# Two-layer adaLN kernel: layer-1 experts by masked tokens summed in PSUM, gates from modulation columns, folds moved, x loaded first

## The diff under test

Stage I now spreads the one-hot weights into a number: `number[:, j]` holds the row's expert index, and its product with the turned weights gives, in each of 128 rows, the chosen expert of each token. For each block and expert DVE compares that with e and multiplies hT (hm, two buffers); TensorE multiplies the masked tokens by the expert's weights and sums all eight and the bias in one PSUM bank. The gates come from the modulation columns; TensorE spreads them along the identity. Layer 0's folds run on DVE in stage A, layer 1's on GpSimd in stage F. c is loaded in rows and transposed, x in four parts, the first two right behind c, and gup behind most of layer 0's other loads. The table of times differs for B, C, E to I.

```diff
-            def experts(b, t, h, until):
-                half = E // 2
-                for u in range(t, t + 2):
-                    key = ("ffn", b, u, h)
-                    ps = take("W", key, until)
-                    filled(mm(ps, hT[:, cols(b, u)], ewg[:, b, h * half:(h + 1) * half, :]
-                              .rearrange("p e d -> p (e d)"), start=True, stop=True), key)
...
+                def spread(k):
+                    key, ring = ("expert", b, k), ("gate", "up")[k]
+                    ps = take(ring, key, 0.5 * (k + 1))
+                    for j in range(NQ):
+                        last = mm(ps[:, j * P:(j + 1) * P], number[:, j, :], wT[:, b, k, :], start=True, stop=True)
+                    filled(last, key)
...
+                    for t in range(TPB):
+                        last = mm(sums[k][:, t * P:(t + 1) * P], hm[:, i % 2, t * P:(t + 1) * P], ewg[:, b, e, :],
+                                  start=False, stop=(e == E - 1), skip_group_check=True)
...
+                yield 0.001, "gud", [("wT", 1, b)]
+                moved(pe, ("wT", 1, b))
+                spread(0)
+                spread(1)
+                pe.wait_ge(folded1, FOLD1[1])
+                start_sum(0)
+                for i, (k, e) in enumerate(steps_d):
+                    if i == E:
+                        yield (i + 1.1) / 18, "g", ()
+                        start_sum(1)
+                    else:
+                        yield (i + 1.1) / 18
+                    masked_step(i, k, e)
...
-                                ins = v.scalar_tensor_tensor(out=x, in0=ps[:, i * D:(i + 1) * D],
-                                                             scalar=wpad[:, b, u, h * half + i:h * half + i + 1], in1=x,
-                                                             op0=ALU.mult, op1=ALU.add)
...
+                    ins = v.scalar_tensor_tensor(out=hm[:, i % 2, :], in0=ps, scalar=float(e), in1=hT[:, bcols(b, k)],
+                                                 op0=ALU.is_equal, op1=ALU.mult)
...
+            def gates(l):
+                pe.wait_ge(gcol_ready, l + 1)
+                ps = take(("gate", "up")[l], ("gates", l), 0.9)
+                for h in range(2):
+                    for b in range(B):
+                        c = (h * B + b) * D
+                        last = mm(ps[:, c:c + D], gcol[:, l, 2, h, b:b + 1].broadcast_to([P, P]), ident[:, :],
                                   start=True, stop=True)
+                filled(last, ("gates", l))
...
+            def folds():
+                ps = ready(dve, ("gates", 0)).rearrange("p (h b d) -> p h b d", h=2, b=B)
+                for b in range(B):
+                    v.tensor_tensor(wout0g[:, b, :], wout0[:, :], ps[:, 0, b, :], ALU.mult).then_inc(folded, 1)
+                dve.wait_ge(down_in, 16 * (1 + NQ))
+                for b in range(B):
+                    for w in (downg, dbiasg):
+                        n = w.shape[2]
+                        ins = v.tensor_tensor(w[:, b], w[:, B - 1], ps[:, 1, b, :].unsqueeze(1).broadcast_to([P, n, D]),
+                                              ALU.mult)
...
                 yield from norm(0, b, 0.0, 0.03)
                 if b == 0:
-                    columns()
+                    columns(0)
+                    gate_columns(0)
                     prepare()
+                    columns(1)
+                    gate_columns(1)
+                    folds()
...
+            load_x(0)
+            sp.dma_start(downg[:, B - 1], a["L0_ffn_down_proj"].rearrange("e i h -> i e h")).then_inc(down_in, 16)
+            load_x(1)
             sp.dma_start(wr[:, :], a["L0_ffn_router_weight"].rearrange("e h -> h e"), allow_slow_non_contiguous=True).then_inc(moe_in, 16)
+            sp.wait_ge(consts, N_CONST)
+            for j in range(NQ):
+                sp.dma_start(dbiasg[Q * j:Q * j + E, B - 1, j, :], a["L0_ffn_down_bias"]).then_inc(down_in, 16)
```

More of the change, by code:

```diff
@@ L135, in adaln_two_layers @@
         psum = ctx.enter_context(nc.psum_tensor("psum", [P, 8, 512], F32))
-        RING = {"T": [0, 1], "M": [2, 3], "U": [4], "gate": [5], "up": [6], "down": [7], "W": [5, 6, 7]}
+        RING = {"T": [0, 1], "M": [2, 3], "U": [4], "gate": [5], "up": [6], "down": [7]}
         x_sb = sb("x_sb", [P, B * TB, D])
@@ L160, in adaln_two_layers @@
         modc1 = sb("modc1", [P, 2, 6, B])
-        gate = sb("gate", [P, 2 * B, 2, D])
+        gcol = sb("gcol", [P, 2, 3, 2, B])
+        gate1 = sb("gate1", [P, 2, B, D])
         gamma = sb("gamma", [P, 1])
@@ L270, in adaln_two_layers @@
         bank_freed = [sem(f"bank{i}_freed") for i in range(8)]
-        x_in = [sem(f"x_in{b}") for b in range(B)]
+        x_in = [[sem(f"x_in{b}{k}") for k in range(NBLK)] for b in range(B)]
+        down_in = sem("down_in")
         c_in = sem("c_in")
-        mod_in = sem("mod_in")
+        mod_in = [sem(f"mod_in{l}") for l in range(2)]
         w0_in = sem("w0_in")
@@ L312, in adaln_two_layers @@
         bo_added = sem("bo_added")
-        ffn_acc = sem("ffn_acc")
+        hm_ready = sem("hm_ready")
+        ffn_step = [sem(f"ffn_step{k}") for k in range(NBLK)]
         x_out = sem("x_out")
@@ L327, in adaln_two_layers @@
         uses, frees = [0] * 8, [0] * 8
-        RING_OF = {"T": "T", "M": "M", "U": "U", "g": "gate", "u": "up", "d": "down", "W": "W"}
+        RING_OF = {"T": "T", "M": "M", "U": "U", "g": "gate", "u": "up", "d": "down"}
         def next_banks(letters):
@@ L372, in adaln_two_layers @@
         steps_d = [(k, e) for k in range(NBLK) for e in range(E)]
[L373 to L376, removed]
+        N_CONST = 1 + NQ + 4 + 2 + 3 + 3 + 3 * NF + 4
+        FOLD = [B, 3 * B - 1]
+        FOLD1 = [2 * B, 4 * B]
+        DMAS_C, DMAS_W0, DMAS_MOE, DMAS_W1, DMAS_FFN1 = 2, 4, 5, 8, 9
         N_IDENT = 4
@@ L394, in setup @@
             def setup():
-                pe.wait_ge(mod_in, 16 * DMAS_MOD)
-                pe.wait_ge(silu_ready, 1)
-                ps = take("M", "modc", 0.0)
+                pe.wait_ge(c_in, 16 * DMAS_C)
+                pe.wait_ge(consts, N_IDENT)
+                ps = take("T", "c", 0.0)
+                filled(nc.tensor.transpose(ps[:, 0:2 * B], c_rows[:, :], ident[0:2 * B, 0:2 * B]), "c")
                 for l in range(2):
+                    ps = take("M", ("modc", l), 0.0)
+                    pe.wait_ge(mod_in[l], 16)
+                    moved(pe, "c")
                     for k in range(6):
-                        c = (l * 6 + k) * B
-                        last = mm(ps[:, c:c + B], wmod[:, l, k * D:(k + 1) * D], silu_c[:, l * B:(l + 1) * B],
-                                  start=True, stop=True)
[L403 to L414, removed]
+                        last = mm(ps[:, k * B:(k + 1) * B], wmod[:, l, k * D:(k + 1) * D],
+                                  silu_c[:, l * B:(l + 1) * B], start=True, stop=True)
+                    filled(last, ("modc", l))
+            def gates(l):
[5 more added lines that the diff above has]
+                        last = mm(ps[:, c:c + D], gcol[:, l, 2, h, b:b + 1].broadcast_to([P, P]), ident[:, :],
+                                  start=True, stop=True)
+                filled(last, ("gates", l))
             def stage_a(b):
@@ L423, in stage_a @@
                 if b == 0:
-                    pe.wait_ge(consts, N_CONST)
+                    yield 0.13, "gu", ()
+                    gates(0)
                 yield 0.2, "M", ()
@@ L468, in stage_a @@
                                    0.25 + 0.65 * (t + (0.9 if n == 2 else 0.7)) / TB)
-                    if b == 0 and t == GATES_AT:
-                        yield 0.25 + 0.65 * (t + 0.85) / TB, "MM", ()
-                        gates()
+                    if b == 0 and t == 2:
+                        gates(1)
                 yield 0.94, "T", ()
@@ L544, in turn_weights @@
                            ("wT", i, b), 0.96)
[L546 to L551, removed]
             def stage_c(b):
@@ L591, in stage_d @@
                 pe.wait_ge(folded, FOLD[1])
+                moved(pe, ("gates", 0))
                 for i in range(len(steps) + 2):
@@ L739, in stage_i, with start_sum, masked_step @@
-            def stage_i(b):
[L740 to L746, removed]
+            def stage_i(b):
+                sums = {}
+                def spread(k):
[4 more added lines that the diff above has]
+                    filled(last, key)
+                def start_sum(k):
+                    sums[k] = take(("down", "gate")[k], ("ffn", b, k), 0.5 * (k + 1) + 0.05)
+                    mm(sums[k], wT[:, b, k, :], ebg[:, b].rearrange("p t d -> p (t d)"),
+                       start=True, stop=False, skip_group_check=True)
+                def masked_step(i, k, e):
+                    if e == E - 1:
+                        moved(pe, ("expert", b, k))
+                    else:
+                        pe.wait_ge(hm_ready, (b * NBLK + k) * (E - 1) + e + 1)
```

(104 more changed lines are left out.)

96 lines of the change are left out of this document (30 added, 66 removed), and 8 rows, old and new, of the table TIMES.

## The program it belongs to

```python
mod = (silu(c) @ wmod).reshape(2, 6, 1, 128)              # for each layer
sa, ca, ga, sb, cb, gb = (mod[:, i] for i in range(6))
ga = (2 * (ga >= 0) - 1) * maximum(abs(ga), 0.25)         # gb likewise
h = layernorm(x) * (1 + ca) + sa
x = x + ga * attention(h)
h = layernorm(x) * (1 + cb) + sb
x = x + gb * ffn(h)
# layer 1: ffn(h) picks one expert a token
onehot = one_hot(argmax(softmax(relu(h @ w1 + b1) @ w2 + b2)), 8)
for e in range(8):
    mask = onehot[..., e:e + 1]
    routed += (einsum("bsh,hd->bsd", h * mask, expert_W[e]) + expert_b[e]) * mask
```

## Baseline

| | value |
|---|---|
| time, median of 3 runs | 437.12 us (437.07 to 442.99) |
| profiled execution, its own time | 436.77 us |
| its span | 435.0 us |
| PE busy | 344.4 us (79%) |
| DVE busy | 303.4 us (70%) |
| ACT busy | 196.1 us (45%) |
| GpSimd (POOL) busy | 38.5 us (9%) |
| mean granted TensorE clock | 0.893 of full |

### Profiler output for the unedited kernel

The page is one execution under the profiler, slowest core; times in us unless marked ns, Lnnn a source line. Parts: engine busy times, 40 slices in busy tenths (PEclk is TensorE's granted clock), DMA queues, the critical chain, the costliest instruction groups (busy, mean ns, idle before and its releaser), DMA issues. The chain is left out here.

```text
span 435.0 us, 6096 instructions
## 1 busy us (share of the span) xinstructions
PE 344.4 (79%) x2112; PEld 219.4 (50%) x2112; DVE 303.4 (70%) x867; ACT 196.1 (45%) x351; POOL 38.5 (9%) x55
## 2 busy tenths in 40 slices
PE   2778647868799999768983999977948799995764
PEld 2655532546556447554542566676625355772321
DVE  1458966375866446864899976686798788864775
ACT  2457343449576344465531269973332264325000
POOL 5000995000000000002000000002000000000000
PEclk9989696999899999957986999988966599998899
DMA  7720000000033210003201110000000000001001
GB/s 198 165 76 2 1 2 0 2 2 2 1 149 99 96 47 3 1 2 128 107 12 49 48 50 0 0 2 0 2 0 0 2 0 2 0 0 50 0 0 49
DMA packets 16238, 14.64 MB, mean 34 GB/s; under 512 B 5264, under 2 KB 13904, under 8 KB 16208
## 3 DMA queue, kind: packets, MB, share of 16 engines
q1 hardware_dynamic: 15344, 13.20, 9.9%
q10 hardware_dynamic: 864, 1.05, 0.8%
HBM read 13.13 MB, written 1.11 MB: 33 GB/s over the span
## 5 line engine op out<-in xcount | busy, mean ns | idle before, releaser
L573 PE MATMUL psum<-hT,gup 128*128 128x512 f32 x128 | 64.8, 631 | 0.0
L583 PEld LDWEIGHTS psum<-downg,act_sb 128*128 128x128 f32 x256 | 33.8, 196 | 25.0 <-DVE act_sb L1300 14.0
L896 ACT ACTIVATE t_sb<-psum,gub 128x512 f32<-128x512 f32 x32 | 22.0, 687 | 50.3 <-PE psum L573 31.3
L583 PE MATMUL psum<-downg,act_sb 128*128 128x128 f32 x256 | 35.0, 281 | 9.7 <-DVE act_sb L1300 9.7
L736 PE MATMUL psum<-ewg,hT 128*128 128x512 f32 x64 | 34.4, 661 | 6.8 <-DVE x_sb L1445 6.8
L1445 DVE SCALAR_TENSOR_TENSOR x_sb<-psum,wpad,x_sb 128x128 f32<-128x128 f32 x128 | 35.0, 343 | 5.3 <-PE psum L736 4.6
L573 PEld LDWEIGHTS psum<-hT,gup 128*128 128x128 f32 x128 | 23.4, 201 | 20.8 <-issue 20.1
L1287 DVE SCALAR_TENSOR_TENSOR t_sb<-t_sb,wb 128x512 f32<-128x512 f32 x32 | 22.5, 702 | 13.2 <-ACT t_sb L896 12.8
L827 ACT ACTIVATE featT<-psum 128x512 f32<-128x512 f32 (+1 forms) x48 | 23.7, 526 | 16.9 <-PE psum L387 16.6
L387 PE MATMUL psum<-ident,feat 128*128 128x128 f32 x160 | 27.6, 313 | 1.8 <-ACT featT L827 1.8
L387 PE MATMUL psum<-ident,xn 128*128 128x128 f32 x64 | 13.0, 355 | 19.8 <-issue 10.1
(11 more groups left out here) (190 smaller groups left out, 638.5 us busy)
## 6 DMA issues: line engine op xcount, KB each, us to landing
wb<-w_rows SPq DMA_DIRECT2D x16, 512.0 KB, 3.8
x_sb<-in_L_attn_x_dram SPq DMA_DIRECT2D x2, 512.0 KB, 9.1
gup<-_L_ffn_gate_up_proj_dram SPq DMA_DIRECT2D x1, 1024.0 KB
out_dram<-x_sb SPq DMA_DIRECT2D x4, 256.0 KB, 2.4
featT<-in_L_wmod_dram ACTq DMA_DIRECT2D x2, 384.0 KB, 5.6
downg<-in_L_ffn_down_proj_dram SPq DMA_DIRECT2D x1, 512.0 KB
ewg<-in_L_ffn_expert_W_dram SPq DMA_DIRECT2D x1, 512.0 KB
wqkv<-in_L_attn_w_kv_dram ACTq DMA_DIRECT2D x1, 128.0 KB, 7.3
```

The lines of the kernel that those rows point to most:

```text
L573: filled(mm(ps, gup[:, e, c:c + I], hT[:, bcols(b, k)], start=True, stop=True), key)
L583: last = mm(sums[k][:, t * P:(t + 1) * P], act_sb[:, i % 2, t * P:(t + 1) * P], downg[:, b, e, :], start=False, stop=(e == E - 1), skip_gr ...
L896: freed(fn(t_sb[:, i % 2, :], ready(act, key), ACT.Gelu_apprx_sigmoid, bias=gub[:, 0, e:e + 1]), key)
```

## Timing with the edit

Faster: a run takes 4.8% less time than it did.

The changed kernel takes 416.36 us (median of 10 runs, 415.77 to 418.90), the kernel before 437.48 us beside it. The ratio is 0.9515, with a 95% interval from 0.9481 to 0.9549: 21 us less. The profiled execution spans 414.5 us, with a mean granted TensorE clock of 0.909.

A forecast was written before the change was run, and what follows sets the result against it. Two stretches were taken to matter: layer 0's first tile loop for batch 0, bounded by TensorE's tile pace, and the last expert stage, set by TensorE. Gains 7 + 1 + 5 = 13 us gave 424 us, 415 to 433 in 8 of 10 cases.

The forecast's parts named there:

- Stage A: Layer 0's first tile loop, batch 0: about 13 us taken from DVE by column gates and moved folds, 7 us counted as gain.
- The pace of 4 us: Layer 0's first tile loop, batch 0: the loop cannot run faster than TensorE's tile pace of some 4 us.
- The start: Start of the kernel: loading x first and splitting it gives about 1 us.
- The folds on DVE: Stage A: layer 0's folds, about 4 us, move to DVE where it idles 6.43 us before its rms step.
- The feared 8 us for late biases: Stage A, strongest opposing case: folds wait for bias loads issued late on SyncE's queue; DVE holds the stage back 8 us.
- The last stage: Last expert stage: TensorE sets 16 steps, some 15 to 17 us plus 3 us, against 25 us; gives 5 us.
- Batch 0's experts and the order: Batch 0's expert stage under batch 1's attention, TensorE full: extra spreading costs 2 us, DVE's relief gives about 2 us back.

## Afterwards

### Why the prediction was right on the side and short by 8 us

**The cause.** The change made the kernel 21 us faster. Its gates, folds and loads give 5 to 7 us of that by themselves; the rest comes from the new order of the stages and the masked experts, and most of it only from the two together. The table gives the corners that were run, as ratios to the kernel before measured beside them. Each has an interval of about 0.4% to either side. No run has masked experts without stage A's changes.

| gates, folds, loads | table of times | experts | ratio |
|---|---|---|---|
| new | old | old | 0.9883 |
| old | new | old | 0.9991 |
| new | new | old | 0.9739 |
| new | old | masked | 0.9939 |
| new | new | masked | 0.9515 |

Stage A's changes alone are worth 1.2% (5 us). The new order alone is worth nothing, and 1.4% on top of stage A's. The masked experts give 2.2% (10 us) in the new order; in the old one they cost 0.6%, which is within the two intervals. The profiled executions show where. qsel holds the selected queries of layer 1's attention; behind the last one come batch 1's attention proper, its router and the last expert stage. Times are in us; where two stand, the first is without stage A's changes and the second with them.

| table of times | experts | first qsel to last qsel | last qsel to end of last sum |
|---|---|---|---|
| old | old | 91.0, 89.2 | 87.1, 87.3 |
| new | old | 85.4, 84.0 | 90.2, 92.5 |
| old | masked | 91.9 | 90.1 |
| new | masked | 83.9 | 81.6 |

So the new order does two things. Between the first and the last qsel it gives 5 to 8 us, whichever form the experts have; at the last qsel itself the runs in the new order are 3, 5 and 10 us ahead of their fellows in the old one. What differs there is batch 0's router of layer 1: in the old order its result comes 2 us ahead of batch 1's last qsel (343.1 and 345.1 us in the kernel before), in the new one 9 us behind it (339.7 and 330.2 us). No run moves that step alone, so this reason is not shown.

Behind the last qsel the new order costs 3 to 5 us with the old experts and gives 8.5 us with the masked ones. The reason is the place of batch 0's experts. In batch 1's attention TensorE is full (48.27 of 49 us busy with all masked steps beside it), and in batch 1's router it is idle (7.53 of 18 us). The new order runs 7 of the 16 steps in the attention and 9 behind it. With one number of the table changed so that all 16 masked steps lie in the attention, the kernel took 426.7 us instead of 416.4 us, and was equal to it up to the last qsel. The masked form takes 21.6 us of DVE for both batches where the old sums took 35.0 us, and so fits better beside a router that itself runs on DVE. With the old experts put back in the new order the kernel took 426.0 us: eight of their sums held up the router on DVE, whose steps came 3.7 us apart instead of 0.7 us, and eight more were left behind its result. A masked step is also shorter than a round of the old form (0.97 us against 2.86 us); the runs do not separate that from the smaller DVE time.

**Stage A: the mechanism right, the size too small.** The prediction counted about 13 us taken from DVE, and 7 us of it as gain, as TensorE's pace of 4 us a tile would hide the rest. From the first normalised tile to the first product with smov, which comes right behind the tile loop, the kernel before takes 55.5 us and the changed one 44.7 us: 10.8 us. Put back alone, 26 products on GpSimd made this stretch 6.5 us longer and the kernel 8 us slower; six wide DVE instructions made it 4.9 us longer and the kernel 6 us slower, of which 1.1 us came from two memsets that the test added. So some 2 us were hidden and not 6 us. The pace of 4 us was the term that was off: in the changed kernel successive tiles start 3.2 to 3.3 us apart (39.81, 43.12 and 46.36 us), and the kernel before has a pair 3.4 us apart already (31.73 and 35.11 us).

**The start: mis-sized.** The prediction gave the earlier x 1 us, without a reason for the size. The first statistics start 4.0 us earlier, the first normalised tile 2.7 us earlier, as DVE waits for the second half of x, and the first feature 3.6 us earlier. The modulation products came earlier too, at 4.91 us where they started at 8.02 us, with the sigmoid of c at 4.39 us instead of 7.31 us.

**The folds on DVE: right.** They were to fit in a gap of 6.43 us. In the changed kernel's profiled execution they cost 1.5 us (the root ready at 17.79 us, DVE there at 19.29 us). Where the sums ahead of the root took 3.58 us instead of 1.95 us, as in the execution with all masked steps in the attention, they cost nothing (18.82 and 18.85 us). The feared 8 us for late biases did not come.

**The step that was missing: what the moved folds cost.** The prediction counted what leaves stage A and carried it to the end. Of the 13.5 us by which the changed kernel leads at the end of stage A, 7.8 us were left at the first qsel. Layer 1's folds went to stage F, where a DVE instruction of 0.41 us took 2.57 us beside a fold of 2.67 us. Without the four expert folds the first qsel came 2.9 us earlier, and the kernel took 412.4 us instead of 416.4 us, which is at the edge of its interval. The other half of the loss fits the new order: by itself, in the kernel before, it puts the first qsel 2.9 us later. The Trainium skill says in "SBUF — State Buffer", section "Who interferes with whom", that GpSimd and DVE share a pair of ports, which whoever issues first keeps for the whole instruction, and that DVE's tensor_scalar can be one of the instructions that need it. By that statement a short DVE instruction that starts beside a fold should end just behind it, and the trace agrees: GpSimd's fold started at 196.02 us and ended at 198.69 us, DVE's tensor_scalar started at 196.41 us and ended at 198.98 us.

**The last stage: the mechanism right, the size 1 us too large.** Some 5 us were forecast from TensorE setting the pace at 0.9 to 1.1 us a step. The step took 0.97 us, DVE was never waited for long, and the stage gained 3.8 us (25.0 to 21.2 us).

**Batch 0's experts and the order: the step that failed.** Batch 0's experts were to cost 2 us and give 2 us, since they lie under the attention of batch 1, and the new table of times had no term at all. In the old order the masked steps do lie there, and they cost more than they give: with stage A's changes that attention takes 49.3 us with them and 45.0 us with the old form. The new table moved more than half of the steps out of it, and with the table put back the kernel took 433.8 us. From the last qsel to the routing result the changed kernel takes 60.4 us, with all steps in the attention 71.5 us.

**The sum.** The forecast of 424 us was 8 us too high. By the leads over the kernel before in the profiled executions, the terms that it had came out as 2.7 us for the start (forecast 1), 10.8 us for stage A (7), 1.6 us for batch 1's attention and router with batch 0's experts beside them (0), and 3.8 us for the last stage (5). Two had no term: 5.7 us lost between stage A and the first qsel, and 7.1 us gained from there to the last qsel, which the new order gives. The range held, but two misses of 6 to 7 us on either side nearly cancel in it, and that is luck.

### What to carry to other kernels

A schedule table in a diff is a change of its own: find which stage each step then lies beside, and compare the busy time of the engine it needs in that stage. Work moved from a full engine's stage to an idle one's can gain even when it costs more in itself: here 9 of 16 steps did. Work moved to GpSimd, or to another time there, must be priced by what it does to DVE's rows beside it, at both places.

### What the runs showed that was not expected

- A stretch with little work on TensorE is followed by slower work. With all masked steps in the attention, or with the old table, TensorE was idle for more than half of the router, its granted clock fell to 0.72 and 0.68 there, and the same 16 records at the head of the last stage took 3.78 us with the old table where the changed kernel, whose clock was 0.92 in the router, took 2.05 us. From the routing result to the end of the last sum these two runs took 24.2 and 23.5 us, the changed kernel 21.2 us: 2 to 3 us at this place. Filling the router with masked steps thus did two things; how the 10 us divide in all was not tried. The rows are of the run with the old table, and of the changed kernel:

```profile
408.14 3.78 PE L731 MATMUL psum<-wT,number 128*128 128x128 f32 x16 [0.47 <-ACT wT L894]
```

```profile
391.77 2.05 PE L731 MATMUL psum<-wT,number 128*128 128x128 f32 x16 [0.47 <-ACT wT L894]
```

- Near the start the same 16 records of sums over sq took 3.54 us before, after an idle time of 2.16 us, and 1.95 us after, with 0.36 us idle ahead. The changed kernel has the gate products between (1.91 us from 13.35 us), where TensorE was idle before, but they are not enough: with all masked steps in the attention, a change that bears on nothing so early, the same sums took 3.58 us behind the same products and the same 0.36 us. Of the eight profiled executions with the gate products three have 1.95 us and five have 3.6 us. So the 1.6 us belong to the execution and not to the change. The granted clock is 1.00 in all three stretches, so that column does not explain it; the cause stays open. The rows are of the kernel before, of the changed one, and of the run with all masked steps in the attention:

```profile
18.41 3.54 PE L430 MATMUL psum<-ones,sq 128*128 128x1 f32 x16 [2.16 <-ACT sq L797]
```

```profile
15.63 1.95 PE L432 MATMUL psum<-ones,sq 128*128 128x1 f32 x16 [0.36 <-ACT sq L814]
```

```profile
15.03 3.58 PE L432 MATMUL psum<-ones,sq 128*128 128x1 f32 x16 [0.36 <-ACT sq L814]
```
